# Moving the silu of the convolved rows and the first projection into the middle of the next step of a sequence-mixing layer

## The chip, the cores and the metric

The program runs on one core of a Trainium2 chip. The metric is the device time of one execution in microseconds (us), as a median of repeated runs. The core has five engines that run side by side, each in the order in which its own instructions are written: PE (matmuls), DVE (vector), ACT (activation functions), POOL and SP (here only for issuing transfers). They wait for each other through semaphores alone.

## The reference, cut to what matters

The model has several layers; the change touches one, `_L1_conv_ref`, the sequence-mixing layer. For each of 4 images (128 channels, 64 x 64 positions, so L = 4096):

```python
o = einsum('bihw,io->bohw', x, lin1_w) + lin1_b
o = silu(depthwise_conv3x3(o, dw_w) + dw_b)
s = einsum('bcl,cd->bld', o.reshape(b, c, h*w), fc_in_w)      # 128 -> 32
y1 = mamba2(s, ...)                                            # along the sequence
y2 = flip(mamba2(flip(s), ...))                                # and backwards
o = (y1 + y2) @ fc_out_w                                       # 32 -> 128, then batch norm
return sigmoid(conv4_w . o + conv4_b) * x + x
# mamba2(u): z, x, B, C, dt = u @ W_in;  x, B, C = silu(causal_conv(x, B, C))
#   dt = softplus(dt + dt_bias);  h_t = exp(-dt*exp(A_log)) h_{t-1} + dt x_t B_t
#   y_t = C_t . h_t + D x_t;  y = y * silu(z);  y = y * rsqrt(mean(y*y) + 1e-5) * norm_w;  return y @ W_out
```

## The kernel before

**Tiling.** The layer (`mamba_layer`) cuts each image into 8 blocks of 512 positions, 32 blocks in all. Channels lie on partitions; forward and backward direction share a tile, 64 partitions each. Recurrence within a block is done as masked matmuls over 4 chunks of 128 positions; only one state per chunk is carried on.

**Steps.** One written-out loop over `g` = 0 to 49 drives every engine. In one step three blocks are at work: block `g` in the convolution (`n`), block `m` = g - 9 in the projections and the states' sums, block `q` = g - 17 in the outputs. So g = 0 to 8 has convolutions alone, g = 9 to 16 convolutions and projections, g = 17 to 32 all three (called full steps below), g = 33 to 40 projections and outputs, g = 41 to 49 outputs alone. The lag of 9 is there because a direction runs over the whole image: an image's taps need all its 8 first projections.

**What sets the order.** Nothing is scheduled by a program: the order in which each engine's block writes its instructions is the order in which they run, and an instruction that waits holds up all that stand behind it on its engine. The names used below:

- conv taps: the 9 multiply-adds of the depthwise convolution on DVE (`conv_taps`, L1474 to L1478), in three pieces of 4, 2 and 3; conv silu: ACT's silu of the result (L1644); fc: the first projection on PE (L1712), copied by ACT to `S2` (L1614).
- taps: the 8 transfers that SP issues for a block (L1381) from `S2` into `S4`; SP may start when PE's z projection of the block before has read the buffer. B and C: projections from `S4` (L1698, first 4 matmuls of a step), then silu on ACT (L1622). x and z: the other two (L1698, last 4; silu at L1639 and L1641).
- decays: DVE's 8 masked log decays of block q + 1 (L1457); the exponents: ACT's L1659, L1660 (decay into the chunk) and L1661 (decay within it).
- CE: the product with C (L1508); G: PE's C-B products (L1721); GL: DVE's 8 products of G, dt and decay (L1514), which wait for G and the exponents; y: PE's output sums (L1759 and L1763), which wait for GL; YZ: DVE's gate (L1525).
- Norm: ACT's square (L1633), PE's mean (L1796), ACT's Ln and Exp (L1671, L1673), which together make the inverse root; YN: DVE's product with it (L1504), one step later; out: PE's output projection of it (L1743); bn: PE's projection into the batch norm's statistics (L1801), DVE's statistics (L1553).
- lin1: PE's first matmul of the layer for block g + 2 (L1692). cum: PE's running sums of the log decays (L1771). dt: PE's small matmuls for dt (L1782), which need fc's copy; ct: the sums at the end of an image (L1813, L1814), which need DVE's dt (L1557, L1559).

ACT holds one set of function tables at a time: silu is in one, Ln and Exp in another, so a step has two table loads (L1647, written by hand in front of the exponents, and one that the build puts in front of the first silu behind them).

**Banks.** PSUM banks 0 to 2 go round (4 banks before g = 17) among fc, B, C, lin, x, z, tB, bn and tx; a list `of_step` gives the turn, and PE waits until the bank's last user has been read. Bank 3 belongs to the norm and out.

Of the kernel before, what the change touches and what calls it, by code (L numbers as in the profile page):

```python
# [10 lines left out]
ACT = mybir.ActivationFunctionType  # L11
ALU = mybir.AluOpType
# [6 lines left out]
BANK = 512  # L19
# [1226 lines left out]
def mamba_layer(nc, d, X, C):  # L1246
# [7 lines left out]
    with stage_semaphores(nc, tag) as sem, ExitStack() as ctx:  # L1254
# [69 lines left out]
        def valid(n):  # L1324
            return 0 <= n < NBLK
# [12 lines left out]
        turn = 2  # L1338
        for g in range(STEPS):
            q, m, n = g - P2, g - A2, g - 1  # L1340
            of_step = [("fc", n), ("B", m), ("C", m), ("out", q - 1), ("lin", g + 2), ("x", m), ("z", m), ("tB", m), ("rms", q), ("bn", q - 1), ("tx", m)]
            if dt_image(g) is not None:
                of_step.append(("ct", dt_image(g)))
            for kind, i in of_step:
                if not valid(i):
                    continue
                if kind in ("rms", "out"):
                    uses.append((kind, i, 3))
                else:
                    turn = (turn + 1) % (4 if g < P2 else 3)  # L1350
                    uses.append((kind, i, turn))
# [9 lines left out]
        def bank(kind, i):  # L1361
            return ps[:, BANK_OF[kind, i], :]
# [42 lines left out]
        def _(v):  # L1405
# [87 lines left out]
            for g in range(STEPS):  # L1493
                q, m, n = g - P2, g - A2, g
                b = dt_image(g - 1)
                if b is not None:
# [2 lines left out]
                    v.tensor_scalar(NCS[:, b % 2, :, :], sums[:, 0:2 * NC].rearrange("p (r c) -> p r c", r=2), -1.0, None, ALU.mult).then_inc(ncs_ready, 1)  # L1499
                    v.wait_ge(ncs_ready, 1 + 2 * b + 1)  # L1500
                    v.tensor_tensor(EL[:, b % 2, :, :], sums[:, 2 * NC:4 * NC].rearrange("p (r c) -> p r c", r=2), NCS[:, b % 2, :, :], ALU.add).then_inc(ncs_ready, 1)
                if valid(q - 1):
                    v.wait_ge(rs_ready, 1 + q)
                    v.tensor_tensor(SQ[:, :], YZ[:, :], bank("rms", q - 1), ALU.mult).then_inc(yn_ready, 1)  # L1504
                if valid(q):
                    b, j = block_out(q)
                    v.wait_ge(ecs_ready, 1 + 2 * q + 2)
                    v.tensor_tensor(CE[:, :], CT[:, j * BANK:(j + 1) * BANK], CE[:, :], ALU.mult).then_inc(ce_ready, 1)  # L1508
                    v.wait_ge(g_done, 1 + q + 1)
                    v.wait_ge(e_ready, 1 + q + 1)  # L1510
                    for r in range(2):
                        for c in range(QC):
                            at = E[:, r, c * P:(c + 1) * P]
                            last = v.scalar_tensor_tensor(at, ps[:, CUM + r, c * P:(c + 1) * P], cols(DT, b, r, QC * j + c), at, ALU.mult, ALU.mult)  # L1514
                        last.then_inc(gl_ready, 1)
                if valid(m - 1):
                    state_sums(m - 1)
                if valid(q) and q % NJ == 0:
# [60 lines left out]
        def _(a):  # L1579
# [21 lines left out]
            for g in range(STEPS):  # L1601
# [7 lines left out]
                        ins = a.activation(ECH[h, b % 2, :], bank("ct", b)[h, (2 + r) * NC:(3 + r) * NC], ACT.Exp)  # L1609
                    ins.then_inc(ech_ready, 1)  # L1610
                if valid(n):
                    b, j = divmod(n, NJ)
                    a.wait_ge(fc_done, 1 + n + 1)
                    a.activation(S2[DM * b:DM * b + DM, PAD + j * BANK:PAD + (j + 1) * BANK], bank("fc", n)[DM * b:DM * b + DM, :], ACT.Copy).then_inc(s_ready, 1)  # L1614
                if valid(m):
                    b, j = block_in(m)
                    if valid(q):
                        a.wait_ge(g_done, 1 + q + 1)
                        a.wait_ge(ce_ready, 1 + q + 1)
                    for k, (dst, done, ready, kind) in ((1, (BT, b_done, b_ready, "B")), (2, (CT, c_done, c_ready, "C"))):  # L1620
                        a.wait_ge(done, 1 + m + 1)
                        a.activation(dst[:, j * BANK:(j + 1) * BANK], bank(kind, m), ACT.Silu, bias=W["conv_b"][:, k:k + 1]).then_inc(ready, 1)  # L1622
                if valid(q - 1):
                    b, j = block_out(q - 1)
                    a.wait_ge(out_done, 1 + q)
                    a.activation(S2[DM * b:DM * b + DM, PAD + j * BANK:PAD + (j + 1) * BANK], bank("out", q - 1)[DM * b:DM * b + DM, :], ACT.Copy).then_inc(s2_ready, 1)
# [7 lines left out]
                if valid(m):  # L1634
# [4 lines left out]
                    a.activation(XS[:, :], bank("x", m), ACT.Silu, bias=W["conv_b"][:, 0:1]).then_inc(x_ready, 1)  # L1639
                    a.wait_ge(z_done, 1 + m + 1)  # L1640
                    a.activation(ZS[:, j * BANK:(j + 1) * BANK], bank("z", m), ACT.Silu).then_inc(z_ready, 1)  # L1641
                if valid(g):
                    a.wait_ge(dw_ready, 1 + g + 1)
                    a.activation(O2[:, g % 2, :], O2[:, g % 2, :], ACT.Silu).then_inc(o2_ready, 1)  # L1644
                b = dt_image(g)
                if b is not None or valid(q) or valid(q + 1):
                    a.add_instruction(mybir.InstLoadActFuncSet(name=nc.get_next_instruction_name(), ins=[], outs=[], act_func_set_id=LN_AND_EXP))  # L1647
# [35 lines left out]
        def _(t):  # L1683
# [22 lines left out]
            t.wait_ge(cleared, 1 + 7)  # L1706
            for g in range(STEPS):
                q, m, n = g - P2, g - A2, g - 1
                if valid(n):
                    b = n // NJ  # L1710
                    t.wait_ge(o2_ready, 1 + n + 1)
                    t.matmul(front("fc", n)[DM * b:DM * b + DM, :], W["fc_in"], O2[:, n % 2, :], start=True, stop=True, tile_position=(0, DM * b)).then_inc(fc_done, 1)  # L1712
                if valid(q):
                    b, j = block_out(q)
                    t.wait_ge(tm_ready, 1 + 2 * q + 2)
# [20 lines left out]
                if valid(m):  # L1736
                    t.wait_ge(s4_loaded, 1 + (m + 1) * 2 * DC * 16)
                    project(m, "B", 1, b_done)
                    project(m, "C", 2, c_done)
                if valid(q - 1):  # L1740
                    b = (q - 1) // NJ
                    t.wait_ge(yn_ready, 1 + q)
# [1592 lines left out]
```

## Time and profile before

| | us |
|---|---|
| median of 3 runs | 6998.37 |
| lowest, highest | 6992.87, 6998.54 |
| the profiled execution | 6990.62 |
| its span, first to last instruction | 6988.8 |

The layer stands at about 1165 to 2050 us of the span; the layer after it reads all that it wrote, so time taken off the layer's chain is taken off the whole. In rows of the timeline the columns are: start, duration, engine, line, operation, tiles written <- read, shapes, count, and in brackets the idle time of the engine just before, with what ended it. An idle engine costs something only where others wait for what it does next.

### The profile page before, as it was taken

The page shows a single profiled execution, that of the slowest core. Times are in us where ns is not written, and L with a number is a line of the kernel's source. Part 1 is how long each engine was busy: PE and PEld are TensorE (multiplying, and loading weights), DVE is VectorE, ACT ScalarE, POOL GpSimd, SP SyncE. Part 2 cuts the span into 40 slices and gives each one's busy share as a digit, 9 for nine tenths or more (in the row PEclk, how much of TensorE's full clock was granted, in tenths as well). Part 3 has the DMA queues.
Part 4 walks back from the last instruction along what each step waited for, and adds up shares of the span by engine and source line. Part 5 has one row for each costly group of instructions (what it writes and reads, how often), then busy time and mean ns, then how long its engine had stood idle before and what let it go on. Part 6 is the DMA issues. An engine that isn't in the chain of part 4 may idle for free. (4 is left out here: it accounts for less than half of the span.)

```text
span 6988.8 us, 91206 instructions
## 1 busy us (share of the span) xinstructions
PE 5781.4 (83%) x34114; PEld 2141.0 (31%) x34114; DVE 5907.3 (85%) x12973; ACT 5112.7 (73%) x3300; POOL 1399.9 (20%) x1495
## 2 busy tenths in 40 slices
PE   7887987788859998778888788888788888788887
PEld 2222222344424443322222322232322222222222
DVE  7878888677557775889999989999899998999997
ACT  3323321345545553799999999999999999999997
POOL 4444452011125663210101010001100000100000
PEclk8888987888869998999999999999999999999998
DMA  3111110100000000000000000000000000000000
GB/s 125 55 41 53 46 29 5 31 24 23 22 10 1 1 1 4 8 1 1 1 1 1 1 1 1 1 1 1 13 1 1 1 1 13 1 1 1 1 13 13
DMA packets 44452, 95.37 MB, mean 14 GB/s; under 512 B 7783, under 2 KB 9577, under 8 KB 42730
## 3 DMA queue, kind: packets, MB, share of 16 engines
q1 hardware_dynamic: 43114, 88.44, 3.8%
q8 instruction: 275, 4.51, 0.3%
q0 software_dynamic: 896, 1.06, 0.2%
q14 instruction: 167, 1.37, 0.1%
HBM read 39.14 MB, written 33.55 MB: 10 GB/s over the span
## 5 line engine op out<-in xcount | busy, mean ns | idle before, releaser
L2899 ACT ACTIVATE aa_tanh<-aa_tanh 128x4096 f32<-128x4096 f32 (+11 forms) x1120 | 3655.1, 3333 | 70.2 <-DVE aa_tanh L3083 69.8
L3083 DVE TENSOR_SCALAR aa_tanh<-aa_f_times,aa_g_bias 128x1024 f32<-128x1024 f32 (+25 forms) x5120 | 3061.0, 649 | 214.9 <-PE aa_scores L2950 206.6
L2950 PE MATMUL aa_scores<-aa_tanh,consts_sb 128*32 128x512 f32 (+13 forms) x19328 | 2145.0, 562 | 228.3 <-ACT aa_tanh L2899 227.8
L2950 PEld LDWEIGHTS aa_scores<-aa_tanh,consts_sb 128*32 128x32 f32 x19328 | 637.8, 113 | 1471.2 <-issue 1004.2
L2860 POOL TENSOR_SCALAR aa_group_normed<-x_rows,norm_scale,aa_shift_plus 128x128 f32<-128x128 f32 x216 | 182.6, 856 | 2304.9 <-PE aa_turned L2988 2304.9
L2961 PE MATMUL aa_out_sum<-aa_weights,aa_normed 128*128 128x512 f32 (+3 forms) x1152 | 623.2, 624 | 2.2 <-DVE aa_normed_T L3091 2.1
L3189 DVE SCALAR_TENSOR_TENSOR x_rows<-aa_turned,consts_sb,x_rows 128x128 f32<-128x128 f32 x1728 | 597.6, 346 | 0.0
L860 PE MATMUL near_weights_spread<-near_tap_weights,near_spread_consts 36*64 36x512 f32 x3200 | 429.9, 649 | 67.9 <-DVE near_weighted L507 57.5
L2098 PE MATMUL qa_out<-qa_hidden_rows,qa_weights_in 128*128 128x512 f32 x1024 | 474.8, 607 | 0.0
L880 PE MATMUL near_out_sum<-near_weighted,near_w_out 128*128 128x512 f32 x576 | 349.6, 738 | 104.4 <-DVE near_weighted L507 104.4
L496 DVE TENSOR_TENSOR near_weights_spread<-near_weights_spread,near_values 128x1024 f32<-128x1024 f32 x256 | 314.0, 1227 | 121.2 <-PE near_weights_spread L860 120.7
L3002 PE MATMUL aa_turned<-last_expert_w_centred,aa_group_T 128*128 128x512 f32 x480 | 278.5, 663 | 141.5 <-DVE x_rows L3189 133.5
L427 POOL TENSOR_TENSOR near_tap_weights<-near_hat_y_mask,near_hat_x 128x1024 f32<-128x1024 f32 x144 | 340.2, 2374 | 273.7 <-PE near_weights_spread L860 214.3
L2891 ACT ACTIVATE aa_weights<-aa_scores,aa_weights_in 128x1024 f32<-128x1024 f32 (+5 forms) x320 | 307.9, 962 | 78.6 <-PE aa_scores L2950 78.4
L3002 PE MATMUL aa_turned<-first_expert_w_centred,aa_group_T 128*128 128x512 f32 x384 | 231.5, 687 | 132.8 <-DVE x_rows L3189 132.6
L507 DVE TENSOR_TENSOR near_weighted<-near_weighted,near_weights_spread 128x1024 f32<-128x1024 f32 x256 | 312.6, 1221 | 17.0 <-DVE near_weights_spread L496 0.5
L2961 PEld LDWEIGHTS aa_out_sum<-aa_weights,aa_normed 128*128 128x128 f32 x1152 | 177.6, 194 | 436.8 <-issue 421.6
L2867 POOL TENSOR_TENSOR x_rows<-x_rows,aa_normed_T 128x512 f32<-128x512 f32 x32 | 52.5, 1640 | 1262.4 <-DVE aa_normed_T L3108 1262.4
L2050 ACT ACTIVATE qa_hidden_rows<-qa_hidden 128x512 f32<-128x512 f32 x320 | 169.9, 595 | 152.7 <-PE qa_hidden L2089 152.7
L2098 PEld LDWEIGHTS qa_out<-qa_hidden_rows,qa_weights_in 128*128 128x128 f32 x1024 | 184.7, 190 | 282.1 <-issue 282.1
L731 ACT ACTIVATE near_bn_out<-near_out_sum,near_bn_shift,near_bn_scale 128x1024 f32<-128x1024 f32 x16 | 19.3, 1204 | 302.2 <-PE near_out_sum L880 302.2
L1401 POOL TENSOR_TENSOR l_decay_steps<-consts_sb,l_decay_log 128x512 f32<-128x512 f32 x64 | 72.8, 1157 | 735.8 <-PE l_sums L1771 665.2
(431 smaller groups left out, 6582.0 us busy)
## 6 DMA issues: line engine op xcount, KB each, us to landing
near_offsets<-near_offset_staged SPq DMA_DIRECT2D x45, 512.0 KB, 3.0
l_taps<-l_scan_in_out SPq DMA_DIRECT2D x256, 64.0 KB, 2.0
x_rows<-in_x SPq DMA_DIRECT2D x4, 2048.0 KB, 15.7
near_offset_y<-near_offsets SPq DMA_DIRECT2D x15, 512.0 KB, 4.0
near_offset_x<-near_offsets SPq DMA_DIRECT2D x15, 512.0 KB, 4.6
near_mask<-near_offsets SPq DMA_DIRECT2D x15, 512.0 KB, 5.3
out_x<-x_rows SPq DMA_DIRECT2D x3, 2048.0 KB, 6.3
out_x<-x_rows SPq DMA_DIRECT2D x1, 1536.0 KB, 6.9
```

What stands on the lines that cost most here:

```text
L427: pool.tensor_tensor(PP[:, n % PR_, :], HY[:, cy, :], HX[:, cx, :], ALU.mult).then_inc(p_ready, 1)
L496: v.tensor_tensor(out.rearrange("p s (r w) -> p s r w", w=WW), w.rearrange("p s (r w) -> p s r w", w=WW), V[:, :, at:at + 8 * VW].rearrang ...
L507: v.tensor_tensor(PR[:, at, :], PR[:, at, :], wp[:, PAIR["s", U, t] % 3, :, :].rearrange("p s n -> p (s n)"), ALU.add).then_inc(added, 1)
L860: last = t.matmul(wp[o:o + 64, r, s, :], e[64 * h:64 * h + 36, :], PP[64 * h:64 * h + 36, n % PR_, s * BANK:(s + 1) * BANK], start=True, s ...
L880: last = t.matmul(acc[:, s, :], WO2[:, s, :], PR[:, gi % 3, s * BANK:(s + 1) * BANK], start=g == 0, stop=g == NGR - 1)
L2098: last = t_.matmul(fo[:, n % 2, :], W2T[:, SET * q + g, :], HR[:, q % 2, g, :], start=q == 0 and g == 0, stop=q == NQ - 1 and g == SET - 1)
L2899: a.activation(TH[:, u % PLACES, 0:length], TH[:, u % PLACES, 0:length], ACT.Tanh).then_inc(th_ready, 1)
L2950: last = t.matmul(sp_[32 * q:32 * q + 32, n % 2, s:e], W2S[:, tt, :], TH[:, p, o + s:o + e], start=tt == 0 and (b == CHUNK or not diagonal ...
L2961: last = t.matmul(op[:, s0:(h + 1) * BANK], UN[:, j * P:(j + 1) * P], ET[:, n % 2, s0 - lo:(h + 1) * BANK - lo], start=j == 0, stop=n == c ...
L3002: t.matmul(bank("e", E), MT[:, G % 2, k * P:(k + 1) * P], weights_of(G)[1][:, 4 * h:4 * h + 4, :].rearrange("p e c -> p (e c)"), start=Tru ...
L3083: ins = v.tensor_scalar(TH[:, p, at[q]:at[q] + w - s], FR[:, m % 2, lo + s:CHUNK], GB[:, key:key + 1], None, ALU.add)
L3189: v.scalar_tensor_tensor(x, bank("e", E)[:, e * P:(e + 1) * P], GT_[:, G % 2, c:c + 1], x, ALU.mult, ALU.add).then_inc(sum_step if e < 3 e ...
```

## The change

Four things move, nothing is added or taken out:

1. ACT's conv silu leaves the end of step g and becomes the first activation of step g + 1 (for `n` = g - 1).
2. fc on PE leaves the start of the step and goes behind B and C; ACT's copy of it goes behind the silus of B and C.
3. DVE's YN goes behind CE and GL.
4. The list of bank turns follows: B, C, fc in place of fc, B, C.

```diff
-            of_step = [("fc", n), ("B", m), ("C", m), ("out", q - 1), ("lin", g + 2), ...]
+            of_step = [("B", m), ("C", m), ("fc", n), ("out", q - 1), ("lin", g + 2), ...]
 @block.vector
-                if valid(q - 1):
-                    v.wait_ge(rs_ready, 1 + q)
-                    v.tensor_tensor(SQ[:, :], YZ[:, :], bank("rms", q - 1), ALU.mult).then_inc(yn_ready, 1)
                 if valid(q):
 ...
                         last.then_inc(gl_ready, 1)
+                if valid(q - 1):
+                    v.wait_ge(rs_ready, 1 + q)
+                    v.tensor_tensor(SQ[:, :], YZ[:, :], bank("rms", q - 1), ALU.mult).then_inc(yn_ready, 1)
 @block.scalar
                 if valid(n):
-                    b, j = divmod(n, NJ)
-                    a.wait_ge(fc_done, 1 + n + 1)
-                    a.activation(S2[...], bank("fc", n)[...], ACT.Copy).then_inc(s_ready, 1)
+                    a.wait_ge(dw_ready, 1 + n + 1)
+                    a.activation(O2[:, n % 2, :], O2[:, n % 2, :], ACT.Silu).then_inc(o2_ready, 1)
 ...
+                if valid(n):
+                    b, j = divmod(n, NJ)
+                    a.wait_ge(fc_done, 1 + n + 1)
+                    a.activation(S2[...], bank("fc", n)[...], ACT.Copy).then_inc(s_ready, 1)
 ...
-                if valid(g):
-                    a.wait_ge(dw_ready, 1 + g + 1)
-                    a.activation(O2[:, g % 2, :], O2[:, g % 2, :], ACT.Silu).then_inc(o2_ready, 1)
 @block.tensor
-                if valid(n):
-                    b = n // NJ
-                    t.wait_ge(o2_ready, 1 + n + 1)
-                    t.matmul(front("fc", n)[...], W["fc_in"], O2[:, n % 2, :], ...).then_inc(fc_done, 1)
 ...
                     project(m, "C", 2, c_done)
+                if valid(n):
+                    b = n // NJ
+                    t.wait_ge(o2_ready, 1 + n + 1)
+                    t.matmul(front("fc", n)[...], W["fc_in"], O2[:, n % 2, :], ...).then_inc(fc_done, 1)
```

PE at the start of a full step (in the changed file fc is L1739, G L1717 and the states' sums L1730; L1698 is B and C, L1743 out, L1692 lin1):

```order
-L1712 MATMUL l_sums<-l_conv_silu,l_weights 32x512
-L1721 MATMUL l_sums<-l_C_T,l_B_T 128x128 x8
-L1734 MATMUL l_sums<-l_x_tokens,l_B_decayed 64x64 x8
-L1698 MATMUL l_sums<-l_taps,l_weights 64x512 x4
+L1717 MATMUL l_sums<-l_C_T,l_B_T 128x128 x8
+L1730 MATMUL l_sums<-l_x_tokens,l_B_decayed 64x64 x8
+L1698 MATMUL l_sums<-l_taps,l_weights 64x512 x4
+L1739 MATMUL l_sums<-l_conv_silu,l_weights 32x512
 L1743 MATMUL l_sums<-l_squares,l_weights 32x512
 L1692 MATMUL l_sums<-x_rows,l_weights 128x512
```

fc moved from ahead of G to behind B and C, so it now stands between them and out.

DVE over the border of a full step (L1553 ends a step; YN is L1504 before and L1515 after, CE L1508 and L1505, GL L1514 and L1511):

```order
 L1553 BN_STATS l_stats<-l_sums 128x6
-L1504 TENSOR_TENSOR l_squares<-l_y_gated,l_sums 128x512
-L1508 TENSOR_TENSOR l_C_decayed<-l_C_T,l_C_decayed 128x512
-L1514 SCALAR_TENSOR_TENSOR l_decay<-l_sums,l_dt,l_decay 128x128 x8
+L1505 TENSOR_TENSOR l_C_decayed<-l_C_T,l_C_decayed 128x512
+L1511 SCALAR_TENSOR_TENSOR l_decay<-l_sums,l_dt,l_decay 128x128 x8
+L1515 TENSOR_TENSOR l_squares<-l_y_gated,l_sums 128x512
```

YN, which waits for the inverse root, moved behind the two products that don't.

ACT from z's silu to the first silu of the next full step, before:

```order
L1641 ACTIVATE l_z_silu<-l_sums 128x512
L1644 ACTIVATE l_conv_silu<-l_conv_silu 128x512
L1647 ACT_TABLE_LOAD
L1659 ACTIVATE l_C_decayed<-l_sums 64x512
L1660 ACTIVATE l_C_decayed<-l_sums 64x512
L1661 ACTIVATE l_decay<-l_decay 128x1024
L1667 ACTIVATE l_x_tokens<-l_sums 128x512
L1671 ACTIVATE l_sums<-l_sums,consts_sb 128x512
L1673 ACTIVATE l_sums<-l_sums 128x512
L1614 ACTIVATE l_scan_in_out<-l_sums 32x512
L1622 ACT_TABLE_LOAD
L1622 ACTIVATE l_B_T<-l_sums,l_weights 128x512
```

and after (z's silu is L1644, conv silu L1613, B's silu L1621):

```order
L1644 ACTIVATE l_z_silu<-l_sums 128x512
L1647 ACT_TABLE_LOAD
L1659 ACTIVATE l_C_decayed<-l_sums 64x512
L1660 ACTIVATE l_C_decayed<-l_sums 64x512
L1661 ACTIVATE l_decay<-l_decay 128x1024
L1667 ACTIVATE l_x_tokens<-l_sums 128x512
L1671 ACTIVATE l_sums<-l_sums,consts_sb 128x512
L1673 ACTIVATE l_sums<-l_sums 128x512
L1613 ACT_TABLE_LOAD
L1613 ACTIVATE l_conv_silu<-l_conv_silu 128x512
L1621 ACTIVATE l_B_T<-l_sums,l_weights 128x512
```

The conv silu moved from in front of the exponents to behind the inverse root, and the load of silu's tables now stands in front of it and no longer in front of B's silu.

## Rows read from the trace of the kernel before

**Rows 1.** Full steps: length, busy PE, PEld, DVE, ACT, POOL (count), granted clock, DMA.

```profile
1373.00:1728.00 355.00, 296.44 (x1889) 150.38 (x1889) 266.81 (x606) 180.91 (x261) 38.12 (x30) 0.85 0.09 23
```

**Rows 2.** Groups by line: count | busy us, mean ns | idle before, what ended it.

```profile
L1504 DVE TENSOR_TENSOR l_squares<-l_y_gated,l_sums 128x512 f32<-128x512 f32 x32 | 22.0, 687 | 115.0 <-ACT l_sums L1673 115.0
```

**Rows 3.** Timeline, DVE: YZ of blocks q = 0 and q = 15.

```profile
1372.47 0.69 DVE L1525 TENSOR_TENSOR l_y_gated<-l_sums,l_z_silu 128x512 f32<-128x512 f32 x1 [0.15 <-PE l_sums L1763]
...
1727.52 0.69 DVE L1525 TENSOR_TENSOR l_y_gated<-l_sums,l_z_silu 128x512 f32<-128x512 f32 x1 [1.98 <-PE l_sums L1763]
```

**Rows 4.** Timeline, DVE, one full step (g = 23).

```profile
1506.63 0.69 DVE L1504 TENSOR_TENSOR l_squares<-l_y_gated,l_sums 128x512 f32<-128x512 f32 x1 [4.88 <-ACT l_sums L1673]
...
1507.83 2.15 DVE L1514 SCALAR_TENSOR_TENSOR l_decay<-l_sums,l_dt,l_decay 128x128 f32<-128x128 f32 x8
...
1514.96 0.69 DVE L1525 TENSOR_TENSOR l_y_gated<-l_sums,l_z_silu 128x512 f32<-128x512 f32 x1
...
1519.95 2.16 DVE L1457 SCALAR_TENSOR_TENSOR l_decay<-l_sums,l_minus_decay_sum,consts_sb 128x128 f32<-128x128 f32 x8 [0.21 <-DVE l_states L1446]
...
1524.86 0.69 DVE L1553 BATCH_NORM_STATS2 l_stats<-l_sums 128x6 f32<-128x512 f32 x1
```

**Rows 5.** Timeline, ACT, the same step.

```profile
1501.22 1.28 ACT L1647 ACT_TABLE_LOAD   x1
1502.52 0.59 ACT L1659 ACTIVATE l_C_decayed<-l_sums 64x512 f32<-64x512 f32 x1
...
1506.01 0.58 ACT L1673 ACTIVATE l_sums<-l_sums 128x512 f32<-128x512 f32 x1
...
1524.38 0.63 ACT L1644 ACTIVATE l_conv_silu<-l_conv_silu 128x512 f32<-128x512 f32 x1 [4.83 <-DVE l_conv_silu L1478]
```

**Rows 6.** Timeline, PE, the same step.

```profile
1501.29 1.88 PE L1712 MATMUL l_sums<-l_conv_silu,l_weights 128*32 128x512 f32 x2 [3.12 <-ACT l_conv_silu L1644]
...
1509.12 1.04 PE L1743 MATMUL l_sums<-l_squares,l_weights 128*32 128x512 f32 x2
1510.10 1.12 PE L1692 MATMUL l_sums<-x_rows,l_weights 128*128 128x512 f32 x2
1511.16 0.44 PE L1759 MATMUL l_sums<-l_D_diag,l_x_tokens 128*64 128x128 f32 x4
...
1513.05 1.09 PE L1763 MATMUL l_sums<-l_C_decayed,l_states 64*64 64x128 f32 x16
...
1516.97 1.94 PE L1698 MATMUL l_sums<-l_taps,l_weights 128*64 128x512 f32 x8
```

**Rows 7.** The same view as rows 1: the start of that step.

```profile
1501.00:1507.80 6.80, 5.86 (x38) 3.35 (x40) 1.92 (x4) 6.05 (x9) 0.00 (x0) 0.50 0.01 4
```

**Rows 8.** Timeline, SP: the taps' issue, in the full step and at g = 36.

```profile
1518.99 4.95 SPq L1381 DMA_DIRECT2D l_taps<-l_scan_in_out  x8
...
1804.51 5.92 SPq L1381 DMA_DIRECT2D l_taps<-l_scan_in_out  x8
```

**Rows 9.** Timeline, PE: B and C at g = 37.

```profile
1811.93 3.48 PE L1698 MATMUL l_sums<-l_taps,l_weights 128*64 128x512 f32 x8 [1.86 <-DMA l_taps<-l_scan_in_out]
```

**Rows 10.** Seven stretches round B and C, g = 34 to 40: length, PE busy, clock.

```profile
1811.90:1816.00 4.10, 3.48 (x8) 0.61 0.00 0
...
sum 20.30, PE 15.52; mean PE 2.22
```

**Rows 11.** Timeline, PE: B and C at g = 14.

```profile
1314.30 3.68 PE L1698 MATMUL l_sums<-l_taps,l_weights 128*64 128x512 f32 x8 [4.20 <-DMA l_taps<-l_scan_in_out]
```

**Rows 12.** Timeline, DVE: dt at the first and second image's end (g = 8, 16).

```profile
1238.00 0.22 DVE L1557 SCALAR_TENSOR_TENSOR l_dt<-l_dt_raw,l_dt_exp 128x64 f32<-128x64 f32 x1 [2.84 <-ACT l_dt_exp L1654]
...
1358.30 0.23 DVE L1557 SCALAR_TENSOR_TENSOR l_dt<-l_dt_raw,l_dt_exp 128x64 f32<-128x64 f32 x1 [2.24 <-ACT l_dt_exp L1654]
```

**Rows 13.** Timeline, PE: G and out in a step of outputs alone (g = 45).

```profile
1945.33 2.08 PE L1721 MATMUL l_sums<-l_C_T,l_B_T 64*128 64x128 f32 x16 [1.75 <-issue]
1948.47 1.88 PE L1743 MATMUL l_sums<-l_squares,l_weights 128*32 128x512 f32 x2 [1.07 <-DVE l_squares L1504]
```

More of the change, by code:

```diff
@@ L1340, in mamba_layer @@
             q, m, n = g - P2, g - A2, g - 1
-            of_step = [("fc", n), ("B", m), ("C", m), ("out", q - 1), ("lin", g + 2), ("x", m), ("z", m), ("tB", m), ("rms", q), ("bn", q - 1), ("tx", m)]
+            of_step = [("B", m), ("C", m), ("fc", n), ("out", q - 1), ("lin", g + 2), ("x", m), ("z", m), ("tB", m), ("rms", q), ("bn", q - 1), ("tx", m)]
             if dt_image(g) is not None:
@@ L1611, in _ @@
                 if valid(n):
-                    b, j = divmod(n, NJ)
-                    a.wait_ge(fc_done, 1 + n + 1)
-                    a.activation(S2[DM * b:DM * b + DM, PAD + j * BANK:PAD + (j + 1) * BANK], bank("fc", n)[DM * b:DM * b + DM, :], ACT.Copy).then_inc(s_ready, 1)
+                    a.wait_ge(dw_ready, 1 + n + 1)
+                    a.activation(O2[:, n % 2, :], O2[:, n % 2, :], ACT.Silu).then_inc(o2_ready, 1)
                 if valid(m):
@@ L1622, in _ @@
                         a.activation(dst[:, j * BANK:(j + 1) * BANK], bank(kind, m), ACT.Silu, bias=W["conv_b"][:, k:k + 1]).then_inc(ready, 1)
+                if valid(n):
+                    b, j = divmod(n, NJ)
+                    a.wait_ge(fc_done, 1 + n + 1)
+                    a.activation(S2[DM * b:DM * b + DM, PAD + j * BANK:PAD + (j + 1) * BANK], bank("fc", n)[DM * b:DM * b + DM, :], ACT.Copy).then_inc(s_ready, 1)
                 if valid(q - 1):
@@ L1708, in _ @@
                 q, m, n = g - P2, g - A2, g - 1
-                if valid(n):
-                    b = n // NJ
-                    t.wait_ge(o2_ready, 1 + n + 1)
-                    t.matmul(front("fc", n)[DM * b:DM * b + DM, :], W["fc_in"], O2[:, n % 2, :], start=True, stop=True, tile_position=(0, DM * b)).then_inc(fc_done, 1)
                 if valid(q):
@@ L1739, in _ @@
                     project(m, "C", 2, c_done)
+                if valid(n):
+                    b = n // NJ
+                    t.wait_ge(o2_ready, 1 + n + 1)
+                    t.matmul(front("fc", n)[DM * b:DM * b + DM, :], W["fc_in"], O2[:, n % 2, :], start=True, stop=True, tile_position=(0, DM * b)).then_inc(fc_done, 1)
                 if valid(q - 1):
```

## The prediction

> **What bounds the kernel now.** I read the busy time by stretch first. In the full steps no engine is full: PE is busy 296 of 355 us, DVE 267, ACT 181 [rows 1]. So a chain of waits sets the step, and the groups by line name it: DVE's YN waits 115.0 us in all for ACT's inverse root [rows 2]. Sixteen YZ from q = 0 to q = 15 lie 355.05 us apart, 23.67 us a step [rows 3]. The timeline of one step shows the circle. DVE ends the decays at 1522.11 (1519.95 + 2.16), then does three conv taps and two products until 1525.55 and has nothing more [rows 4]. ACT has been idle since 1519.55 (1524.38 - 4.83) because its next instruction is the conv silu, which needs those three taps; behind it stand the table load, the exponents and the inverse root, 1.28 us and then 4.07 us from 1502.52 to 1506.59 [rows 5]. Only then do YN, CE and GL run on DVE, after 4.88 us idle [rows 4], and PE's y after them [rows 6]. PE waits in the same place (3.12 us ahead of fc) and then gets a granted clock of 0.50, the 1.2 GHz level, for 6.8 us [rows 6, 7]. The taps don't bind here: issued from 1518.99 [rows 8] they land some 6.5 us later (worked out below), while PE still has fc, G and the states' sums to do ahead of B.
>
> **What the change does to a full step.** Let t = 0 be the end of the decays. Four ways lead from one t = 0 to the next.
>
> ACT's way. The table load (1.28) fits into the idle 4.83 before t = 0, so the exponents and the inverse root end at 4.11 [rows 5]. Then silu's table load and the conv silu, 1.28 + 0.63 and 0.03 between them, at 6.05; fc may start at 6.1. fc, out and lin1 follow on PE: 0.98 each for fc and out (1509.12 to 1510.10, fc has the same size) and 1.06 for lin1 (1510.10 to 1511.16) [rows 6]. y starts at 9.12. It lasts 2.98 (1511.16 to 1513.05 + 1.09) [rows 6], YZ starts 0.05 later, and from YZ's start to the end of the decays is 7.15 (1514.96 to 1522.11) [rows 4]. Step: 9.12 + 10.18 = 19.3.
>
> DVE's way. Its work without the 4.88 idle: from 1506.63 - 4.88 to 1525.55 less 4.88 is 18.92 [rows 4]; a step is never shorter. Up to t = 3.44 come taps and products, then CE, GL and YN, 3.35 together in either order (1506.63 to 1509.98), so YN ends at 6.8. The exponents (at 2.3) and G are there by then. But out stands ahead of y on PE and now waits for YN: 6.85 + 0.98 + 1.06 puts y at 8.9, the step at 19.1. So of the 4.88 us DVE keeps a small wait, at y.
>
> The taps' way. SP issues 0.08 after z is read (1518.91, 1518.99). At g = 36 the issue took 5.92 and B and C began 7.42 after its start, on the landing (1811.93 - 1804.51) [rows 8, 9]; with the usual 4.95 that is 6.45. B and C take 1.94 at full clock (the same form as x and z [rows 6]), 1.87 to the next start; then fc, out, lin1, and from y's start to z's end 7.75 (1511.16 to 1518.91). Sum: 0.08 + 6.45 + 1.87 + 0.98 + 0.98 + 1.06 + 7.75 = 19.17. Moving fc behind B and C is what lengthens this way, by 0.98.
>
> So the ways end within 0.4 us of each other, and whatever disturbs one is no longer covered. The nearest rows are those of g = 34 to 40, seven steps that run on the taps already. There B and C took 15.52 / 7 = 2.22 and not 1.94, since the clock fell in two of the seven [rows 10], and the issue 4.95 to 6.05, four of the seven like the row of 5.92, a mean of 5.55 [rows 8]. That adds 0.28 + 0.60: 20.05. Between 19.3 and this I take 20.0, nearest to steps that have the same bound. Fifteen steps: 15 x (23.67 - 20.0) = **55 off**. Bounds: 19.2 gives 67, 21.3 (below) 36.
>
> **The other steps.** g = 9 to 16: each of these eight waits for the taps (4.20 before B and C [rows 11]), and fc, which lay in that wait, now lies behind it. ACT's copy of fc is hidden by lin1. 8 x 0.98 = **8 on**; up to 15 if fc runs at the low clock (1.88 [rows 6]).
>
> Image ends: dt's Abs, Exp and Ln no longer queue behind the conv silu. DVE waited 2.84 at g = 8 and 2.24 at g = 16 for them, with ct, B and C or G behind [rows 12]: **5 off**. At g = 24 the same chain now stands closer to G, so I count nothing; at g = 32 no convolution is left.
>
> g = 33 to 40 run on the taps, and YN still ends before B and C: nothing. At the two image starts g = 17 and g = 41 the carried states come behind GL and y waits for them; GL without the wait for the inverse root is worth up to the rest of the 115.0 spread over its steps, (115.0 - 15 x 4.88) / 16 = 2.6 each: **3 off** for both.
>
> g = 41 to 49: the exponents had no convolution ahead of them, so only YN's move acts, both ways. GL starts when G ends (1947.41) and not after YN, whose end let out start at 1948.47, and CE (YN and CE together take 1.2 [rows 4]), at some 1948.8: 1.4 earlier. Behind GL, YN (0.6) and out now come before y; out took 1.88 at the low clock [rows 13], 1.04 at the full [rows 6]. Net 0.25 to 1.1 on; I take 0.6, for 9 steps **5 on**, bounds 2 and 10.
>
> Sum: -55 + 8 - 5 - 3 + 5 = -50 us. PE, DVE and ACT do the same instructions, POOL's products and the build's table loads keep their number. The profiled execution (6990.62) lies 7.8 below the median, so I take the 50 from the median: 6998.4 - 50 = **6948**. The measurement can tell about 0.2%, 14 us, from no change.
>
> **The rivals.**
>
> *The clock falls at the taps in every step.* For: B and C at g = 37 ran 3.48 at a mean clock of 0.61 after 1.86 us of waiting [rows 9, 10]. Against: in five of the seven they did not slow down, and the waits left to PE there are short by an estimate from the ways above: G may start 1.3 after t = 0 (two exponents of 0.59), the states' sums at 3.0, B at some 4.2, with 2 to 3 us of work between them. The step is then 19.17 + 0.60 + 1.54 = 21.3, 36 off, net 31 (the other terms give 5 back): 6967. The Trainium skill, "TensorE: Matmul & The Clock Gate", section "HAM oscillation — how this bites in real kernels", describes just this: a matmul loop that waits for a transfer each turn restarts each turn at the lower clock. By that rule this is the likely case; the trace agrees in two steps of seven.
>
> *The gain stays within the noise.* fc and out slow as well (0.84 each) and the long issue each time (+0.4): 21.3 + 1.7 + 0.4 = 23.4, net about 1 on: 6999. This is also how the change could fail to do what it says: z would come so late that ACT is at its table load when the decays end.
>
> *Slower.* PE, waiting for taps, YN and conv silu in turn, stays at the low clock from B to y's end: B and C 1.54, fc, out and lin1 0.84 each, y once more its 2.98 on top of 19.77: 26.8, 15 x 3.1 = 47 on and 5 for the rest: 7050. It turns slower than before from a step of 23.3. Against: the granted clock stood at 0.50 for 6.8 us after 3.12 us without work [rows 6, 7], and no wait of that length is left.
>
> *Everything fits.* 19.2 a step, nothing lost in the last nine: 67 - 8 + 5 + 3 - 2 = 65 off: 6933.
>
> **How the numbers follow.** Forecast 0.57 (by itself 6937 to 6961), clock at the taps 0.20, everything fits 0.13, within the noise 0.06, slower 0.04. Range 6930 to 6976: from just past the best case to a step of about 21.8; it leaves out the last two rivals and the outer parts. Faster by over 0.2%: 0.57 + 0.20 + 0.13 = 0.90; same 0.06; slower 0.04.
>
> **What would show it.** Right: YZ some 20 us apart from q = 1 to 15; no idle time of DVE ahead of YN and CE, a small one ahead of YZ; ACT's exponents right at the end of the decays; B and C on the landing of the taps; granted clock of the full steps near 0.95 and not 0.85. g = 9 to 16 about 1 us longer a step. Wrong: DVE idle ahead of GL for G, PE idle ahead of fc for the conv silu or ahead of out for YN, or a low clock at B, C and fc in most steps.

## The result and the profile after

| | before | after |
|---|---|---|
| median of 4 runs, us | 6998.45 | 6934.37 |
| lowest, highest | 6992.87, 7000.35 | 6929.05, 6943.05 |
| ratio, with its 95% interval | | 0.9908 (0.9897 to 0.9920) |
| the profiled execution's span | 6988.8 | 6930.2 |
| YZ of q = 0 to YZ of q = 15 | 355.05 | 285.85 |

The changed kernel is 64 us faster; 50 had been forecast, with 6930 to 6976 as the range. The full steps fell from 23.67 to 19.06 us. The same stretch in the windows view (length, busy PE, PEld, DVE, ACT, POOL with counts, granted clock, DMA share, GB/s), to hold against [rows 1]:

```profile
1380.00:1665.00 285.00, 255.12 (x1886) 131.15 (x1886) 264.11 (x605) 181.93 (x261) 32.11 (x30) 0.99 0.12 29
```

The work is the same, but DVE is now busy 264 of 285 us, and the granted clock is 0.99 where it was 0.85. In the groups by line (whole program), YN has lost all of its 115.0 us of waiting [rows 2]; fc's wait for the conv silu is 20.1 us:

```profile
L1515 DVE TENSOR_TENSOR l_squares<-l_y_gated,l_sums 128x512 f32<-128x512 f32 x32 | 21.6, 676 | 0.0
L1739 PE MATMUL l_sums<-l_conv_silu,l_weights 128*32 128x512 f32 x64 | 41.5, 735 | 21.1 <-ACT l_conv_silu L1613 20.1
```

One full step, as [rows 4 to 6, 8], in the timeline. DVE:

```profile
1455.67 0.69 DVE L1525 TENSOR_TENSOR l_y_gated<-l_sums,l_z_silu 128x512 f32<-128x512 f32 x1 [0.32 <-PE l_sums L1763]
...
1457.84 2.58 DVE L1446 SCALAR_TENSOR_TENSOR l_states<-l_states,l_chunk_decay 64x64 f32<-64x64 f32 x4
1460.63 2.16 DVE L1457 SCALAR_TENSOR_TENSOR l_decay<-l_sums,l_minus_decay_sum,consts_sb 128x128 f32<-128x128 f32 x8 [0.21 <-DVE l_states L1446]
...
1468.81 0.68 DVE L1515 TENSOR_TENSOR l_squares<-l_y_gated,l_sums 128x512 f32<-128x512 f32 x1
...
1474.74 0.69 DVE L1525 TENSOR_TENSOR l_y_gated<-l_sums,l_z_silu 128x512 f32<-128x512 f32 x1 [0.32 <-PE l_sums L1763]
```

ACT:

```profile
1460.97 1.28 ACT L1647 ACT_TABLE_LOAD   x1
1462.83 0.59 ACT L1659 ACTIVATE l_C_decayed<-l_sums 64x512 f32<-64x512 f32 x1 [0.57 <-DVE l_decay L1457]
...
1466.92 1.28 ACT L1613 ACT_TABLE_LOAD   x1
1468.22 0.63 ACT L1613 ACTIVATE l_conv_silu<-l_conv_silu 128x512 f32<-128x512 f32 x1
```

PE, and SP's issue of the taps:

```profile
1458.37 1.94 PE L1698 MATMUL l_sums<-l_taps,l_weights 128*64 128x512 f32 x8
...
1466.83 1.94 PE L1698 MATMUL l_sums<-l_taps,l_weights 128*64 128x512 f32 x8 [0.31 <-DMA l_taps<-l_scan_in_out]
1468.90 1.05 PE L1739 MATMUL l_sums<-l_conv_silu,l_weights 128*32 128x512 f32 x2
1469.63 1.02 PE L1743 MATMUL l_sums<-l_squares,l_weights 128*32 128x512 f32 x2
1470.58 1.13 PE L1692 MATMUL l_sums<-x_rows,l_weights 128*128 128x512 f32 x2
1471.64 0.44 PE L1759 MATMUL l_sums<-l_D_diag,l_x_tokens 128*64 128x128 f32 x4
...
1460.40 4.94 SPq L1381 DMA_DIRECT2D l_taps<-l_scan_in_out  x8
```

Read it as a circle, with t = 0 at the decays' end (1460.63 + 2.16 = 1462.79). The exponents start 0.04 later, the conv silu ends at 6.06 (1468.85), fc starts at 6.11, y at 8.85, YZ at 11.95, and YZ to the decays' end takes 7.12 (1455.67 to 1462.79): 19.07. B and C meanwhile wait 0.31 for the taps and end at 1468.77, 0.08 before the conv silu: two ways arrive at fc together. DVE idles 0.32 ahead of YZ and 0.21 ahead of the decays, and nowhere else. Three ways level, as forecast, but nothing is lost on top of them.

The layer in all, from lin1's first matmul to the last write of its output, is 74.4 us shorter in the two profiles (882.7 to 808.3). The programs differ by 58.6 in these two, since in the one of after the layer began 5.5 us later and what follows it took 10.2 longer, in lines that the change doesn't touch. In all profiles of this study the start lies between 1163.5 and 1178.3 and the rest between 4935 and 4955, without relation to the change, so that much is scatter of one execution.

### The profile page after: what moved, and what is told of

It reads as the page before. It is cut to its first block and busy times, and to the rows that moved or that the text cites. A ratio compares the mean times of both kernels' runs of the same rounds, so it can differ in the third digit from the quotient of the medians.

```text
span 6930.2 us, 91206 instructions
## 1 busy us (share of the span) xinstructions
PE 5758.5 (83%) x34114; PEld 2132.0 (31%) x34114; DVE 5904.4 (85%) x12973; ACT 5114.4 (74%) x3300; POOL 1392.7 (20%) x1495
## 3 DMA queue, kind: packets, MB, share of 16 engines
q0 software_dynamic: 896, 1.06, 0.2%
## 5 line engine op out<-in xcount | busy, mean ns | idle before, releaser
L880 PEld LDWEIGHTS near_out_sum<-near_weighted,near_w_out 128*128 128x128 f32 x576 | 117.5, 224 | 330.4 <-DVE near_weighted L507 182.1
```

Of the source, the lines that this page charges most:

```text
L880: last = t.matmul(acc[:, s, :], WO2[:, s, :], PR[:, gi % 3, s * BANK:(s + 1) * BANK], start=g == 0, stop=g == NGR - 1)
```

## The experiments

"The step" below is the distance of YZ from q = 0 to q = 15, divided by 15. "Undisturbed" are full steps away from an image's end. The kernel before had medians of 7001.70, 7002.91 and 6998.87 beside them (rows 1 to 4, 5 to 8, 9 and 10 of the table).

| kernel | median us | ratio to before (95%) | step us |
|---|---|---|---|
| conv silu back at the step's end | 6999.69 | 1.0001 (0.9991 to 1.0010) | 23.53 |
| fc back at the step's start | 7028.76 | 1.0033 (1.0021 to 1.0046) | 25.37 |
| YN back ahead of CE | 6933.73 | 0.9897 (0.9881 to 0.9914) | 19.47 |
| before, YN alone moved | 6999.52 | 0.9995 (0.9984 to 1.0006) | 23.46 |
| before, PE kept busy | 7006.52 | 1.0009 (0.9997 to 1.0020) | 23.66 |
| YN alone moved, PE kept busy | 6975.44 | 0.9959 (0.9940 to 0.9977) | 22.24 |
| after, fc early in g = 9 to 16 | 6925.86 | 0.9899 (0.9876 to 0.9921) | 19.07 |
| after, two tap buffers | 6887.12 | 0.9838 (0.9815 to 0.9861) | 19.04 |
| two tap buffers, out behind y | 6870.76 | 0.9811 (0.9789 to 0.9834) | 18.87 |
| the same, one conv tap less | 6874.95 (one run) | | 18.74 |

**Which of the moves makes the gain?** Theory D is the prediction's: DVE's wait for the inverse root holds the step. Its rival, P: PE's row of work, from the exponents through G to y, holds it. The first three kernels each undo one move of the changed kernel, the fourth makes only YN's.

Conv silu back:

```diff
-                if valid(n):                      # ACT, start of the step
-                    a.wait_ge(dw_ready, 1 + n + 1)
-                    a.activation(O2[:, n % 2, :], ..., ACT.Silu).then_inc(o2_ready, 1)
...
+                if valid(g):                      # ACT, behind z's silu
+                    a.wait_ge(dw_ready, 1 + g + 1)
+                    a.activation(O2[:, g % 2, :], ..., ACT.Silu).then_inc(o2_ready, 1)
```

> The changed kernel with the conv silu back at the end of its step on ACT; fc and YN stay moved. Theory P (PE's row of work from G to y sets the step): with t = 0 at the end of the decays the exponents that G needs end at 5.4 again, PE then has G, the states' sums, B, C and now fc as well, out and lin1 ahead of y, part of it at the low clock: y at 14.1 to 15.0 and not at 12.8 as before the change, a full step of 24.3 to 25.2 against 23.67, the whole 15 to 35 us slower than the kernel before. Theory D (the prediction's circle, DVE's wait for the inverse root, with the three moves each giving a part): a step of 21 to 22 and half of the 64 us kept.

The whole gain is gone, though fc and YN stand where the change put them: step 23.53, outside both theories' figures. ACT waits 4.10 for the conv taps again, and DVE's old 4.88 comes back in three pieces (4.84 in all), ahead of CE, GL and YZ:

```profile
1483.21 0.63 ACT L1644 ACTIVATE l_conv_silu<-l_conv_silu 128x512 f32<-128x512 f32 x1 [4.10 <-DVE l_conv_silu L1478]
...
1486.39 0.69 DVE L1505 TENSOR_TENSOR l_C_decayed<-l_C_T,l_C_decayed 128x512 f32<-128x512 f32 x1 [2.01 <-ACT l_C_decayed L1660]
1488.57 2.16 DVE L1511 SCALAR_TENSOR_TENSOR l_decay<-l_sums,l_dt,l_decay 128x128 f32<-128x128 f32 x8 [1.49 <-PE l_sums L1717]
1497.60 0.69 DVE L1525 TENSOR_TENSOR l_y_gated<-l_sums,l_z_silu 128x512 f32<-128x512 f32 x1 [1.34 <-PE l_sums L1763]
```

P had expected more (24.3 to 25.2) because fc now lies between B, C and y. No cost shows: fc and out ran at the same time, both from 1492.2 to 1493.3; they write different 32-column groups of the array.

```profile
1492.21 0.62 PE L1739 MATMUL l_sums<-l_conv_silu,l_weights 128*32 128x512 f32 x1
1492.22 0.62 PE L1743 MATMUL l_sums<-l_squares,l_weights 128*32 128x512 f32 x1
1492.67 0.59 PE L1739 MATMUL l_sums<-l_conv_silu,l_weights 128*32 128x512 f32 x1
1492.67 0.59 PE L1743 MATMUL l_sums<-l_squares,l_weights 128*32 128x512 f32 x1
```

fc back (ACT's copy of fc stays behind the silus of B and C):

```diff
+                if valid(n):                      # PE, start of the step; its bank turn likewise
+                    t.wait_ge(o2_ready, 1 + n + 1)
+                    t.matmul(front("fc", n)[...], W["fc_in"], O2[:, n % 2, :], ...).then_inc(fc_done, 1)
...
-                if valid(n):                      # PE, behind B and C
-                    t.wait_ge(o2_ready, 1 + n + 1)
-                    t.matmul(front("fc", n)[...], W["fc_in"], O2[:, n % 2, :], ...).then_inc(fc_done, 1)
```

> The changed kernel with fc back at the start of PE's step; the conv silu and YN stay moved. Theory P: fc waits for a conv silu that now ends at 6.1 behind two table loads and the inverse root, and G, the states' sums, B and C wait behind fc; PE is idle for some 5 us and at the low clock after it: y at 13.2 (full clock) to 15.7 (low), a full step of 23.4 to 25.9, so nothing or less than nothing is left of the gain. Theory D: the exponents are early and DVE has no wait for the inverse root, so most of the gain stays: a step of 19 to 20.

Slower than before: 25.37. PE stands 5.50 us for a conv silu that now comes behind the inverse root and a table load, G queues behind it and runs at the low clock:

```profile
1464.13 1.92 PE L1712 MATMUL l_sums<-l_conv_silu,l_weights 128*32 128x512 f32 x2 [5.50 <-ACT l_conv_silu L1613]
1465.97 2.04 PE L1721 MATMUL l_sums<-l_C_T,l_B_T 64*128 64x128 f32 x16
```

So neither move works without the other.

YN back (YN alone is the reverse edit, on the kernel before):

```diff
+                if valid(q - 1):                  # DVE, ahead of CE
+                    v.wait_ge(rs_ready, 1 + q)
+                    v.tensor_tensor(SQ[:, :], YZ[:, :], bank("rms", q - 1), ALU.mult).then_inc(yn_ready, 1)
                 if valid(q):
...
-                if valid(q - 1):                  # DVE, behind GL
-                    v.wait_ge(rs_ready, 1 + q)
-                    v.tensor_tensor(SQ[:, :], YZ[:, :], bank("rms", q - 1), ALU.mult).then_inc(yn_ready, 1)
```

> The changed kernel with YN back in front of CE and GL; the conv silu and fc stay moved. Theory P: the inverse root is there at 4.15, DVE waits for it some 0.7 us and then runs through; YZ comes at 12.5 and not at 12.1, a full step of 19.6 against 19.06, some 8 us over the changed kernel in the full steps, 2 to 3 at the image starts, and the last nine steps as before the change: 8 to 12 us slower than the changed kernel. Theory D: YN's wait was the circle, so a good part of the gain goes: a step of 21 or more.

> The kernel before with YN alone moved behind CE and GL. Theory P: y starts when PE has done G, the states' sums, B, C, out and lin1, none of which waits for YN there; full steps unchanged at 23.7, the time within 5 us of the kernel before. Theory D: GL may start when G ends (1505.9 in the step of the rows) and not at 1507.8, so DVE's 4.88 us of idle time falls by 1.9 and the step by as much: 22 us, 25 us less in all.

With YN back the step is 19.47, DVE waiting 0.50 for the inverse root; the layer is 8.9 us longer than in the changed kernel in the two profiles. The medians (6933.73 and 6934.37) don't show it, so the 8 to 12 us expected in the time stay unconfirmed; the step is what speaks against theory D's 21. YN alone on the kernel before gives nothing. The 4.88 splits into the same three waits as above, 4.86 in all:

```profile
1487.03 0.69 DVE L1505 TENSOR_TENSOR l_C_decayed<-l_C_T,l_C_decayed 128x512 f32<-128x512 f32 x1 [2.01 <-ACT l_C_decayed L1660]
1489.21 2.16 DVE L1511 SCALAR_TENSOR_TENSOR l_decay<-l_sums,l_dt,l_decay 128x128 f32<-128x128 f32 x8 [1.49 <-PE l_sums L1721]
1498.27 0.69 DVE L1525 TENSOR_TENSOR l_y_gated<-l_sums,l_z_silu 128x512 f32<-128x512 f32 x1 [1.36 <-PE l_sums L1763]
```

So in the kernel before DVE's row (YN, CE, GL, to YZ) and PE's row (exponents, G, states' sums, B, C, out, lin1, y) seem to have been equally long; the next two kernels test it. Both begin at the exponents, which stood behind the conv silu: what they share had to move.

**How much of it is the clock's?** Before, PE ran 6.8 us of a step at 0.50 [rows 7]; after, the undisturbed steps have none of that. Idle matmuls keep PE busy, in the kernel before and in the one with YN alone moved:

```diff
+                if valid(n) and valid(q):         # PE, ahead of fc
+                    for _ in range(18):
+                        t.matmul(ps[:, HB, QC * DI + 2 * NC:QC * DI + 2 * NC + P], ONES[:, :], ONES[:, :], start=True, stop=True)
```

> The kernel before, with 18 idle matmuls of 128 columns on PE ahead of fc's wait in every full step, into columns of a bank that nothing reads: nothing is moved, only PE does not stand still in the wait for the conv silu. Theory (two rows of equal length, DVE's from YN and PE's from the exponents through G to y): PE's row gets shorter by the clock (G 2.08 to 1.2 us, B and C 2.97 to 1.95), but DVE's waits for the inverse root as before, so the step stays at 23.7 and the time within 10 us of 6998. Rival (the gain of the changed kernel is the clock's): the step falls by 1 to 3 us, the time to 6955 to 6985.

> The same idle matmuls, with YN moved as in the change, so that both rows get shorter: PE's by the clock, DVE's by YN's wait. Theory of the two rows: DVE 18.9 of work + 2.0 of waiting ahead of CE + some 0.6 for G = 21.5, PE's y 1.9 earlier than the 23.8 of YN alone = 21.9; step 21.5 to 22.3, the time 6965 to 6978. Rival (what counts is only that the conv silu stands behind the exponents): the step stays within 0.4 of 23.8, the time within 8 us of 6999. Rival (the clock is all that the change gives): step 19.0 to 20.5, 6935 to 6950.

Both came out as the theory of two rows had it. In the kernel before G falls to 1.16 and the stretch's clock rises to 0.98, and DVE waits its 4.88 for the inverse root all the same: nothing gained. With both rows shortened the step falls to 21.88 (22.24 with the image ends); the waits for G and y shrink to 0.59 and 0.32, the 2.01 ahead of CE stays. The medians of these two also hold a cost of the idle matmuls themselves: at g = 17 G stands behind them, and DVE waits 7.42 for it in the kernel before, which lengthens the way to the first YZ by 7 to 9 us (205.0 to 213.5 there), and the step at g = 25 by 3 to 5. The undisturbed steps tell more: 23.5 against 23.7 without YN's move, 21.88 with it. The kernel before with PE kept busy, DVE's timeline, G on PE, and then the windows view:

```profile
1497.34 0.69 DVE L1504 TENSOR_TENSOR l_squares<-l_y_gated,l_sums 128x512 f32<-128x512 f32 x1 [4.88 <-ACT l_sums L1673]
```

```profile
1494.53 1.16 PE L1724 MATMUL l_sums<-l_C_T,l_B_T 64*128 64x128 f32 x16 [1.42 <-issue]
```

```profile
1400.00:1640.00 240.00, 220.01 (x1628) 131.18 (x1630) 177.86 (x407) 122.71 (x181) 24.06 (x20) 0.98 0.09 23
```

DVE's timeline with YN moved as well:

```profile
1481.49 0.69 DVE L1505 TENSOR_TENSOR l_C_decayed<-l_C_T,l_C_decayed 128x512 f32<-128x512 f32 x1 [2.01 <-ACT l_C_decayed L1660]
1482.78 2.16 DVE L1511 SCALAR_TENSOR_TENSOR l_decay<-l_sums,l_dt,l_decay 128x128 f32<-128x128 f32 x8 [0.59 <-PE l_sums L1724]
1490.78 0.69 DVE L1525 TENSOR_TENSOR l_y_gated<-l_sums,l_z_silu 128x512 f32<-128x512 f32 x1 [0.32 <-PE l_sums L1766]
```

Of the 4.6 us a step that the change brings, the clock with YN's move is worth some 1.4 to 1.9, the clock or YN's move by itself some 0.2 us a step and nothing that the medians show; the rest came only where the exponents stood ahead of the conv silu and fc behind B and C.

**Where does the changed kernel lose?** The prediction charged g = 9 to 16 with fc behind the taps. In the next kernel fc and its copy stand ahead of B and C again, in those steps only:

```diff
+                if valid(n) and g < P2:           # PE, ahead of the wait for the taps
+                    t.wait_ge(o2_ready, 1 + n + 1)
+                    t.matmul(front("fc", n)[...], ...).then_inc(fc_done, 1)
                 if valid(m):
                     t.wait_ge(s4_loaded, ...)
...
-                if valid(n):
+                if valid(n) and g >= P2:          # the copy on ACT and the bank turn in the same way
```

> The changed kernel, but in the first sixteen steps, where no block is in the outputs, fc and its copy stand ahead of B and C again, as before. Theory (the prediction's charge for g=9 to 16: fc behind the taps' wait lengthens the loop of taps): the stretch from lin of the first block to the first YZ is 6 to 10 us shorter than the changed kernel's 206.5, the full steps keep 19.1, the time 6924 to 6930. Rival (the early steps wait for something else, the taps' own transfer, and fc fits beside it): that stretch within 2 us of 206.5, the time as the changed kernel's, 6931 to 6938.

From lin1's first matmul to the first YZ it took 202.45 instead of 206.5, 4.1 less and not 6 to 10. The loop itself behaved as expected: seven periods of B and C (g = 9 to 16) took 102.7 us, against 111.0 in the changed kernel and 101.6 in the one before. But its first B stood 5.0 us later, behind a fc that waits for a convolution, where the changed kernel's has nothing ahead of it. The time came out as expected (6925.86), but not by this: the layer as a whole took 808.2 us in its profile and 808.3 in the changed kernel's, since later steps took back what the early ones gained, and the two ratios' intervals overlap (0.9876 to 0.9921 and 0.9897 to 0.9920). So the loop is shown to be shorter, a gain in the whole is not. The changed kernel's first and eighth B:

```profile
1242.36 1.12 PE L1698 MATMUL l_sums<-l_taps,l_weights 128*64 128x512 f32 x2
...
1353.41 1.12 PE L1698 MATMUL l_sums<-l_taps,l_weights 128*64 128x512 f32 x2 [4.10 <-DMA l_taps<-l_scan_in_out]
```

Two tap buffers, filled in turn:

```diff
-        S4 = sb("taps", [P, 2, BANK])
+        S4 = sb("taps", [P, 2, 2, BANK])          # a semaphore for each, s4_in[m % 2]
...
-                if m:
-                    sp.wait_ge(z_done, 1 + m)
+                if m >= 2:
+                    sp.wait_ge(z_done, 1 + m - 1)
```

> The changed kernel with two buffers for the taps, so that SP's transfers for a block may be issued when z of the block two back is done, not the last one's. Theory (the loop taps, B and C, x, z, next taps sets the early steps and stands level with DVE's row in the full ones): g=9 to 16 get shorter by 2 to 5 us each, 15 to 40 in all; the full steps stay at 18.6 to 19.1, since DVE's work alone is 18.6 to 18.9; the time 6895 to 6922. Rival (the taps' loop alone holds the full steps): these fall to 18.0 or less as well, the time under 6890. Rival (conv taps on DVE and POOL hold the early steps): nothing moves, 6930 to 6938.

47 us less than the changed kernel: the seven periods fell from 111.0 to 73.8 us (5.3 each), those of g = 34 to 40 from 16.8 to 15.1, the full steps stayed at 19.04. The time is 8 us below the least that the theory gave: it counted g = 9 to 16, which gained 37 in seven periods (40 had been its most), and not g = 34 to 40, which gained 12 more. So the taps' loop holds the steps around the full ones, and in these another way is as long. Its step shows which: PE now waits 0.66 for the conv silu ahead of fc, and YZ still waits 0.32 for y:

```profile
1450.11 1.05 PE L1741 MATMUL l_sums<-l_conv_silu,l_weights 128*32 128x512 f32 x2 [0.66 <-ACT l_conv_silu L1615]
...
1455.96 0.69 DVE L1527 TENSOR_TENSOR l_y_gated<-l_sums,l_z_silu 128x512 f32<-128x512 f32 x1 [0.32 <-PE l_sums L1765]
```

That is ACT's way. On top of it the next kernel takes out from between fc and y, and the last one also leaves out the sixth conv tap from block 17 on:

```diff
                 if valid(g + 2):
                     lin1(g + 2)
...
+                if valid(q - 1):                  # PE, behind y; was ahead of lin1
+                    t.wait_ge(yn_ready, 1 + q)
+                    t.matmul(front("out", q - 1)[...], W["w_out"], SQ[:, :], ...).then_inc(out_done, 1)
...
+                    if q:                         # DVE, ahead of YZ
+                        v.wait_ge(yn_ready, 1 + q)
...
                 for k in range(first, end):
+                    if k == 5 and n >= P2:        # the last kernel only
+                        continue
```

> The kernel with two tap buffers, and out moved behind y on PE (ahead of cum), so that y waits for GL, fc and lin1 alone; YZ waits for YN, which ended long before. Theory (with the taps out of the way, the full step of 19.06 is held by ACT's way from the end of the decays through conv silu, fc, out and lin1 to y, with DVE's own work 0.32 shorter): the full steps fall to 18.7 to 18.8 and DVE loses its 0.32 ahead of YZ; the last steps, where y stood behind YN and out, get 0.5 to 1.6 shorter each; in all 8 to 18 us less than two_taps, 6869 to 6879. Rival (DVE's work alone holds 19.06): full steps 19.0 to 19.1, only the last ones move, 6874 to 6884. Rival (nothing is gained, out ahead of cum delays the decays by as much): 6883 to 6891.

> The same without the sixth of the nine conv taps from block 17 on (0.77 us of DVE work left out per step, the convolution is then not the reference's). Theory (DVE's work is the bound once out is out of the way): the full steps fall by 0.7 to 0.8 against late_out, to 18.0. Rival (ACT's or PE's way is as long again): they stay within 0.2 of late_out's step. The time is 6 to 11 us under late_out's by the theory.

The undisturbed full steps fell to 18.79, the last ones from 17.0 to some 15.1, the time by 16 us: the expected numbers, but the reason for the first was wrong. The steps at an image's end, which nobody had counted, got longer by 1.3 to 2.5 (20.18 to 22.65 at g = 25). In the other full steps DVE did not become the bound. It idles more, 0.70 ahead of YZ, and with a conv tap less the step is 18.79 again, the work saved has turned into waits (1.04, 0.28 and 0.57 a step). What the rows show as the bound is a circle through PE and ACT: z comes later, ACT's table load then starts behind z's silu with nothing to spare, the exponents follow it directly, and PE waits 0.66 for the conv silu behind them and then runs through fc, lin1, y and out to the next x and z, 18.79 behind the last ones. No run shortens that circle by itself, so it is read and not tested. The rows of ACT and PE in the kernel with out behind y, then DVE without the tap:

```profile
1446.08 0.60 ACT L1648 ACTIVATE l_z_silu<-l_sums 128x512 f32<-128x512 f32 x1 [0.17 <-PE l_sums L1702]
1446.69 1.28 ACT L1651 ACT_TABLE_LOAD   x1
1447.98 0.59 ACT L1663 ACTIVATE l_C_decayed<-l_sums 64x512 f32<-64x512 f32 x1
```

```profile
1444.09 1.94 PE L1702 MATMUL l_sums<-l_taps,l_weights 128*64 128x512 f32 x8
...
1454.06 1.05 PE L1743 MATMUL l_sums<-l_conv_silu,l_weights 128*32 128x512 f32 x2 [0.66 <-ACT l_conv_silu L1617]
...
1462.88 1.94 PE L1702 MATMUL l_sums<-l_taps,l_weights 128*64 128x512 f32 x8
```

```profile
1458.53 0.69 DVE L1531 TENSOR_TENSOR l_y_gated<-l_sums,l_z_silu 128x512 f32<-128x512 f32 x1 [1.04 <-PE l_sums L1765]
```

The kernel with two tap buffers and out behind y is the fastest here, 6870.76 us: 0.9811 of before, and 64 us below the changed kernel.

## Why the prediction was right, and where it was off

**Which case came out.** The measured 6934.37 lies in the stated range, but 4 us from its end. It is the rival "everything fits" (6933, chance 0.13) that was met, and not the forecast (6937 to 6961, chance 0.57).

**The circle before.** Right that the exponents behind the convolution held the step and that DVE's 4.88 showed it; incomplete in that PE's row was as long, which the kernels with YN alone moved and with PE kept busy showed together. It did no harm, since the change shortens both.

**The full steps: 55 off forecast, 69.2 measured**, 2 more than the outer bound of 67. The ways were right within 0.3: ACT's 19.07 for 19.3, with the conv silu's end at 6.06 for 6.05. The difference is in fc and out, counted one behind the other; where both are ready they overlap (1468.90 to 1471.64 for fc, out and lin1, 2.74 and not 3.02). The mis-sized term is the 0.88 a step added for the clock and the long issue, 15 x 0.88 = 13 us. Clock: the granted clock stayed at 1.0 for stretches of 150 and 130 us of the full steps, although B and C waited for a transfer in 12 of the 16. The seven steps that the charge was taken from wait 0.88 to 1.98 there (1.86 in [rows 9]); of the 12 now, nine wait 0.2 to 0.35 and three 0.97 to 1.34. Issue: 4.9 to 5.0 in all but two of the steps, which have 5.97 and 5.95 and the two longest of the waits. Taking the nearest rows for a bound was sound, taking their mean was not: they had the same bound but longer waits.

**Clock at the taps (0.20)** did not happen. This kernel's loop waits in most turns, 0.31 of 19.07 in the step above, and keeps 2.4 GHz; 1.2 GHz came here after longer waits, as after 2.06 ahead of B at g = 35 (B and C 3.68) and after the 5.50 ahead of fc (fc 1.92, G 2.04). The prediction called this rival the likely case by the Trainium skill, "TensorE: Matmul & The Clock Gate", section "HAM oscillation — how this bites in real kernels". That read the Trainium skill too widely: in the loop that the section describes each wait for a transfer is longer than the work between two waits, and here it is a small part of it.

**g = 9 to 16: 8 on forecast, 9.4 measured** in seven periods (101.6 to 111.0): the mechanism was right. **Image ends: 5 off forecast, 8.1 measured**: the first B came 5.0 earlier, counted from lin1's first matmul, and that of g = 17, counted from g = 16's, 3.2 earlier. DVE's wait for dt went from 2.84 and 2.24 [rows 12] to nothing:

```profile
1240.36 0.22 DVE L1557 SCALAR_TENSOR_TENSOR l_dt<-l_dt_raw,l_dt_exp 128x64 f32<-128x64 f32 x1
...
1366.68 0.21 DVE L1557 SCALAR_TENSOR_TENSOR l_dt<-l_dt_raw,l_dt_exp 128x64 f32<-128x64 f32 x1
```

The cause, though, was in part another one: with fc early again that wait is gone as well, and yet the first B is as late as before. At g = 9 it is fc ahead of B that counted, not dt; at g = 17 no run separates the two.

**Image starts and last steps.** At g = 41 the step lost 2.6 (21.62 to 19.05), the most that had been given for one; of g = 17 alone no run tells. In the seven steps behind it 0.6 each was charged for YN and out ahead of y; it was 0.12 (16.51 to 16.64). One of them, with out at the low clock as in [rows 13] and y behind it:

```profile
1914.61 1.89 PE L1743 MATMUL l_sums<-l_squares,l_weights 128*32 128x512 f32 x2 [2.94 <-DVE l_squares L1515]
1916.42 0.70 PE L1759 MATMUL l_sums<-l_D_diag,l_x_tokens 128*64 128x128 f32 x4
```

The chain is the forecast one, and out behind y gained 1.9 a step in it. But the kernel with YN back does not make these steps shorter (16.8 on the mean), so what YN's move costs there is within the scatter of these steps: the 0.6 was too much. Steps g = 33 to 40, where nothing had been counted, took 4.4 less together, 1.7 of it in the first, which still lost the wait for the inverse root; the rest is within their own scatter (16.1 to 20.2 a step).

The terms of the layer sum to -69.2 (full steps) + 1.5 (up to the first YZ) - 4.4 (g = 33 to 40) - 1.7 (g = 41 on) = -74 us; the measured 64, 56 to 72 by the interval, is less. Which part of the 10 is scatter of single profiles, and whether the layer gives something back to its neighbours, stays open.

## What to carry to other kernels

When one engine's wait is named by the profile, look for a second row of work of the same length behind the same source; moving the waiting instruction alone (YN) then bought nothing here, moving the shared source off the path (conv silu with fc) bought 4.2 of the 4.6 us a step. Take a loss of clock from steps whose waits are like those that will be left. When several ways end level, relaxing one (the taps) pays in the steps that it alone holds.

## What the runs showed of the hardware

Two matmuls of 512 columns that write different 32-column groups ran side by side: fc and out took 1.06 us together (in the kernel with the conv silu back), as much as fc alone in the changed kernel (1.05). The Trainium skill, "TensorEngine Tiling (Array Packing)", section "Key Properties", says that tiles work independently; the trace agrees.

DVE's work has no fixed length. Its four states' products take 2.58 in the step above, beside POOL's product, and 1.21 where POOL starts later. Over the changed kernel they take 1.20 to 1.25 with POOL idle, 1.88 where POOL's product covers 0.86 of them and 2.56 to 2.58 where it covers 1.85 or more. From the timelines of DVE and POOL in the changed kernel:

```profile
1457.61 2.09 POOL L1401 TENSOR_TENSOR l_decay_steps<-consts_sb,l_decay_log 128x512 f32<-128x512 f32 x2 [17.20 <-PE l_sums L1771]
...
1905.59 1.21 DVE L1446 SCALAR_TENSOR_TENSOR l_states<-l_states,l_chunk_decay 64x64 f32<-64x64 f32 x4
...
1906.99 2.04 POOL L1401 TENSOR_TENSOR l_decay_steps<-consts_sb,l_decay_log 128x512 f32<-128x512 f32 x2 [13.36 <-PE l_sums L1771]
```

So the prediction's 18.92 of DVE's work, below which "a step is never shorter", was no bound: with out behind y the step is 18.79, of which DVE idles 0.9.
